# A dense mixture-of-experts layer: weighing the activations ahead of the second matmul, with half-precision parts for two of four token groups

### What is the reference?

```python
logits = xf @ router_w
probs = softmax(logits); topw, topi = top_k(probs, 2)
combine = zeros((n, 8)).at[arange(n)[:, None], topi].add(topw)
h = silu(einsum('nd,edf->nef', xf, w1))
ye = einsum('nef,efd->ned', h, w2)
routed = einsum('ne,ned->nd', combine, ye)
gate, up = halves(xf @ shared_gate_up)
shared = sigmoid(xf @ shared_gate_w) * (silu(gate) * up @ shared_down)
out = x + routed + shared            # 2048 tokens, D = F = 128, float32
```

### Which lines change?

In groups 1 to 3 the weights of a group are turned (`turn_comb`), written to DRAM and read back spread over all partitions (`spread`), one 128x512 tile `bc` per expert. SiLU leaves its result in PSUM, and VectorE multiplies it by `bc` into `hh` (`multiply`). The second layer then has the layer's weights as its stationary operand and 512 tokens as the moving one, with features on the partitions of the result, and sums all nine experts in one PSUM bank (`mixed_down`). The sum is copied to SBUF, turned back by four transposes and added to the input (`copy_back`, `turn_back`, `add_back`). In group 1 the second layer stays float32. In groups 2 and 3 it is made of three half-precision products: the high part of `hh` comes from ScalarE for even and from VectorE for odd experts, the low part is GpSimd's, through three buffers. The routing of group 3 is done earlier, and together with that of group 2. `hidden` waits for `mul_ready` where it waited for `silu_ready`, as the bank is now free after the product.

```diff
+        qflat = qblk[:, :].rearrange("p k a h s -> p (k a h s)")
+        bc = qflat[:, 0:2 * NS * WIDE].bitcast(f32).rearrange("p (e w) -> p e w", e=NS)
+        hl = qflat[:, 2 * NS * WIDE:(2 * NS + 6) * WIDE].rearrange("p (k u w) -> p k u w", k=3, u=2)
+        yT = qflat[:, (2 * NS + 6) * WIDE:(2 * NS + 8) * WIDE].bitcast(f32)
+        cT = wk[:, :].rearrange("p n s -> p (n s)")[0:NS, 0:WIDE]
+        w22 = w1[:, :].rearrange("p n d -> p (n d)")[:, 0:NS * D].bitcast(f16)\
+            .rearrange("p (u e d) -> p u e d", u=2, e=NS)
+        xnT = (xnT2[:, 0], xnT2[:, 1], xnT2[:, 0],
+               gl[:, 0:2 * WIDE].bitcast(f16).rearrange("p (u w) -> p u w", u=2))
+        combs = nc.dram_tensor("combs", (NF, NS, WIDE), f32, kind="Internal").ap()
...
+            def spread(f):
+                sp.wait_ge(combT_copied, f)
+                sp.dma_start(combs[f], cT).then_inc(combs_out, 16)
+                sp.wait_ge(combs_out, 16 * f)
+                for e in range(NS):
+                    if f == 1:
+                        sp.wait_ge(scores_done, TPB * (B - 3 + e // 4))
+                    else:
+                        sp.wait_ge(mul_ready, NS * (f - 2) + e + 1)
+                    sp.dma_start(bc[:, e], combs[f, e:e + 1].to_broadcast([P, WIDE])).then_inc(bc_in[e], 16)
...
+            spread(1)
             store(0)
+            spread(2)
+            spread(3)
...
+            def w2_planes():
+                pool.wait_ge(ffn_in, 16 * 4)
+                pool.wait_ge(w1_lo, W1P)
+                link(G.tensor_copy(w22[:, 0], w2[:, :, :]))
+                G.tensor_tensor(w22[:, 1], w2[:, :, :], w22[:, 0], ALU.subtract).then_inc(w2_split, 1)
+
+            def hidden_low(f, e):
+                n = NS * (f - 2) + e
+                if e % 2:
+                    pool.wait_ge(hi_odd, (NS // 2) * (f - 2) + e // 2 + 1)
+                else:
+                    pool.wait_ge(hi_even, (NS - NS // 2) * (f - 2) + e // 2 + 1)
+                G.tensor_tensor(hl[:, n % 3, 1], hh[:, e], hl[:, n % 3, 0], ALU.subtract).then_inc(lo_ready, 1)
...
+            w2_planes()
+            for f in range(2, NF):
+                for e in range(NS):
+                    hidden_low(f, e)
...
             def silu(f, e):
                 act.wait_ge(hid_done, NH * f + e + 1)
-                if f >= 1:
-                    act.wait_ge(down_done, NS * (f - 1) + e + 1)
-                A.activation(hh[:, e], pH[e % 2][:, :], ACT.Silu).then_inc(silu_ready, 1)
+                A.activation(pH[e % 2][:, :] if f else hh[:, e], pH[e % 2][:, :], ACT.Silu).then_inc(silu_ready, 1)
+
+            def comb_copy(f):
+                act.wait_ge(combT_done, f)
+                if f >= 2:
+                    act.wait_ge(combs_out, 16 * (f - 1))
+                A.copy(cT, pX[0:NS, :]).then_inc(combT_copied, 1)
+
+            def hidden_high(f, e):
+                n = NS * (f - 2) + e
+                act.wait_ge(mul_ready, NS * (f - 1) + e + 1)
+                if n >= 3:
+                    act.wait_ge(down_done, NS * 2 + n - 2)
+                A.copy(hl[:, n % 3, 0], hh[:, e]).then_inc(hi_even, 1)
+
+            def copy_back(f):
+                act.wait_ge(down_done, NS * (f + 1))
+                if f >= 2:
+                    act.wait_ge(turned, f - 1)
+                if f < NF - 1:
+                    A.copy(yT, pO[f % 2][:, :]).then_inc(yT_ready, 1)
+                else:
+                    A.copy(yT[:, 0:S], pO[f % 2][:, 0:S]).then_inc(yT_ready, 1)
+                    A.copy(yT[:, S:2 * S], pO[f % 2][:, S:2 * S]).then_inc(yT_half, 1)
...
             normalise_again(6)
             silu(1, 3)
+            normalise_again(7)
             silu(1, 4)
-            normalise_again(7)
+            xn_high(3)
             silu(1, 5)
             exp_table()
             router_exp(2)
+            router_exp(3)
             silu_table()
             silu(1, 6)
+            comb_copy(2)
             silu(1, 7)
             silu(1, 8)
-            xn_high(3)
+            comb_copy(3)
             silu(2, 0)
             silu(2, 1)
+            copy_back(1)
+            hidden_high(2, 0)
             silu(2, 2)
             silu(2, 3)
+            hidden_high(2, 2)
...
+                elif f == 0:
+                    pe.wait_ge(silu_ready, e - 1)
                 elif e >= 2:
-                    pe.wait_ge(silu_ready, NS * f + e - 1)
+                    pe.wait_ge(mul_ready, NS * (f - 1) + e - 1)
+                elif f == 1 and e == 0:
+                    pe.wait_ge(silu_ready, NS)
+                elif f == 1:
+                    pe.wait_ge(up_ready, 1)
                 elif e == 0:
-                    pe.wait_ge(silu_ready, NS * f)
+                    pe.wait_ge(gated, f - 1)
                 else:
-                    pe.wait_ge(up_ready, f)
+                    pe.wait_ge(mul_ready, NS * (f - 1))
                 for i, (u, v) in enumerate(PAIR):
-                    ins = pe.matmul(pH[e % 2][:, :], w12[:, u, e], xnT2[:, f % 2, v],
+                    ins = pe.matmul(pH[e % 2][:, :], w12[:, u, e], xnT[f][:, v],
                                     start=(i == 0), stop=(i == 2))
                 ins.then_inc(hid_done, 1)
...
+            def mixed_down(f, e):
+                out = pO[f % 2]
+                if e == 0:
+                    if f == 1:
+                        pe.wait_ge(acc_ready, E)
+                    elif f == 2:
+                        pe.wait_ge(acc_ready, NS)
+                        pe.wait_ge(w2_split, 1)
+                    else:
+                        pe.wait_ge(yT_ready, f - 2)
+                if f == 1:
+                    pe.wait_ge(mul_ready, e + 1)
+                    ins = pe.matmul(out[:, :], w2[:, e], hh[:, e], start=(e == 0), stop=(e == E))
                 else:
+                    n = NS * (f - 2) + e
+                    pe.wait_ge(lo_ready, n + 1)
+                    for i, (u, v) in enumerate(PAIR):
+                        ins = pe.matmul(out[:, :], w22[:, u, e], hl[:, n % 3, v],
+                                        start=(e == 0 and i == 0), stop=(e == E and i == 2))
+                ins.then_inc(down_done, 1)
+
+            def turn_comb(f):
+                pe.wait_ge(comb_ready, f + 1)
+                if f >= 2:
+                    pe.wait_ge(lg_ready, NF)
+                    pe.wait_ge(combT_copied, f - 1)
+                for t in range(GRP):
+                    ins = pe.transpose(pX[0:NS, t * P:(t + 1) * P], comb[:, f % 2, t, :], ident)
+                ins.then_inc(combT_done, 1)
+
+            def turn_back(f):
+                pe.wait_ge(yT_ready, f)
+                if f == 1:
                     pe.wait_ge(ct_ready, TPB * B)
+                elif f == 2:
+                    pe.wait_ge(y_ready, B)
+                else:
+                    pe.wait_ge(acc_ready, NS + 1)
+                for t in range(GRP):
+                    if f == NF - 1 and t == TPB:
+                        ins.then_inc(turned, 1)
+                        pe.wait_ge(yT_half, 1)
+                        pe.wait_ge(acc_ready, NS + 2)
+                    ins = pe.transpose(back_bank(f, t)[:, t * P:(t + 1) * P], yT[:, t * P:(t + 1) * P], ident)
+                ins.then_inc(turned, 1)
...
             hidden(1, 3)
             down(1, 0)
             hidden(1, 4)
+            down(1, 1)
             hidden(1, 5)
-            down(1, 1)
             down(1, 2)
+            xn_turn(3)
+            down(1, 3)
             hidden(1, 6)
-            down(1, 3)
+            logits(3)
+            down(1, 4)
             hidden(1, 7)
-            xn_turn(3)
-            down(1, 4)
+            down(1, 5)
+            turn_comb(2)
+            down(1, 6)
             hidden(1, 8)
-            down(1, 5)
+            turn_comb(3)
+            down(1, 7)
             hidden(1, 9)
-            down(1, 6)
             hidden(2, 0)
-            down(1, 7)
             hidden(2, 1)
-            logits(3)
             down(1, 8)
-            down(2, 0)
             hidden(2, 2)
             hidden(2, 3)
+            down(2, 0)
+            turn_back(1)
+            hidden(2, 4)
             down(2, 1)
-            hidden(2, 4)
+            hidden(2, 5)
...
+            def multiply(f, e):
+                n = NS * (f - 1) + e
+                dve.wait_ge(silu_ready, NS * f + e + 1)
+                dve.wait_ge(bc_in[e], 16 * f)
+                if f < 3:
+                    dve.wait_ge(down_done, NS * (f - 1) + e + 1)
+                else:
+                    dve.wait_ge(lo_ready, NS * (f - 3) + e + 1)
+                ins = V.tensor_tensor(hh[:, e], pH[e % 2][:, :], bc[:, e], ALU.mult)
+                if e == E:
+                    ins.then_inc(gated, 1)
+                    dve.wait_ge(gated, f)
+                    dve.wait_ge(hid_done, NH * (f + 1))
+                    ins = V.tensor_tensor(hh[:, e], pH[1][:, :], hh[:, e], ALU.mult)
+                ins.then_inc(mul_ready, 1)
+
```

(185 more changed lines are left out.)

48 lines of the change are left out of this document (30 added, 18 removed).

### What does the profiler show before the change?

How to read it: one execution, slowest core, us unless ns; L and a number is a source line. 1 busy time by engine, 2 the same in 40 slices (tenths; PEclk the granted TensorE clock), 3 DMA queues, 4 the chain that set the end, 5 groups by cost and what they waited for, 6 DMA issues and landing times. The chain is left out here.

```text
span 153.9 us, 4090 instructions
## 1 busy us (share of the span) xinstructions
PE 130.5 (85%) x1379; PEld 95.3 (62%) x1379; DVE 132.2 (86%) x511; ACT 82.2 (53%) x159; POOL 63.4 (41%) x129
## 2 busy tenths in 40 slices
PE   0384593579999998799999999978999999999991
PEld 0263483435775665355687767756777878778770
DVE  4699999679598889999989999999999997796773
ACT  3269198468044116727899805795873244744320
POOL 8319326198988568975923122426200000000000
PEclk9999567559999879999999999999999999999999
DMA  4999366021111002000000000000200020002002
GB/s 145 286 271 229 71 169 159 12 44 33 19 38 42 9 18 51 8 8 0 0 4 6 0 0 4 0 0 0 75 0 0 2 72 0 2 0 72 0 0 68
DMA packets 13284, 7.38 MB, mean 48 GB/s; under 512 B 1696, under 2 KB 12976, under 8 KB 13264
## 3 DMA queue, kind: packets, MB, share of 16 engines
q1 hardware_dynamic: 12816, 6.83, 18.2%
q10 hardware_dynamic: 448, 0.30, 0.6%
HBM read 4.83 MB, written 1.05 MB: 38 GB/s over the span
## 5 line engine op out<-in xcount | busy, mean ns | idle before, releaser
L1500 DVE SCALAR_TENSOR_TENSOR xs<-bank,comb,xs 128x128 f32<-128x128 f32 x128 | 35.9, 342 | 5.5 <-PE bank L1015 5.4
L1015 PEld LDWEIGHTS bank<-w,hh 128*128 128x128 f32 x280 | 35.5, 191 | 6.4 <-issue 1.6
L1015 PE MATMUL bank<-w,hh 128*128 128x128 f32 x280 | 37.3, 278 | 0.6 <-DVE xs L1500 0.4
L996 PE MATMUL bank<-xnT,w 128*128 128x512 f16 x120 | 31.5, 379 | 0.9 <-DVE hh L1481 0.9
L653 ACT ACTIVATE hh<-bank 128x512 f32<-128x512 f32 x36 | 21.0, 594 | 19.6 <-PE bank L996 19.4
L960 PEld LDWEIGHTS bank<-vx,ct 64*64 64x64 f32 x512 | 16.2, 134 | 4.3 <-issue 2.7
L960 PE MATMUL bank<-vx,ct 64*64 64x17 f32 x512 | 17.8, 208 | 0.2 <-DVE ct L1336 0.2
L996 PEld LDWEIGHTS bank<-xnT,w 128*128 128x128 f16 x120 | 11.3, 98 | 8.2 <-issue 1.7
L409 POOL TENSOR_TENSOR kw<-vx,tok 128x128 f32<-128x128 f32 x32 | 12.6, 425 | 5.8 <-DVE tok L1326 3.4
L916 PE MATMUL bank<-qblk,kT 128*64 128x512 f16 x96 | 14.2, 410 | 0.6 <-issue 0.4
L1336 DVE SCALAR_TENSOR_TENSOR ct<-bank,dd 128x512 f32<-128x512 f32 x16 | 10.9, 685 | 2.0 <-PE bank L916 1.6
(11 more groups left out here) (135 smaller groups left out, 232.6 us busy)
## 6 DMA issues: line engine op xcount, KB each, us to landing
xs<-in_x SPq DMA_DIRECT2D x4, 256.0 KB, 5.7
cx<-in_ctx SPq DMA_DIRECT2D x4, 256.0 KB, 6.0
qblk<-qT SPq DMA_DIRECT2D x32, 32.0 KB, 2.0
w<-in_w SPq DMA_DIRECT2D x2, 512.0 KB, 4.5
mr<-in_mr SPq DMA_DIRECT2D x2, 384.0 KB, 7.1
out<-xs SPq DMA_DIRECT2D x3, 256.0 KB, 2.3
gl<-in_gl SPq DMA_DIRECT2D x1, 384.0 KB, 5.3
mr<-pm SPq DMA_DIRECT2D x12, 8.0 KB, 1.9
```

Source lines behind the costliest of these rows:

```text
L996: ins = pe.matmul(pH[e % 2][:, :], w12[:, u, e], xnT2[:, f % 2, v], start=(i == 0), stop=(i == 2))
L1015: ins = pe.matmul(pO[n % 2][:, t * P:(t + 1) * P], hh[:, e, t * P:(t + 1) * P], w2[:, e], start=True, stop=True)
L1500: ins = V.scalar_tensor_tensor(ob[:, a], src[:, t * P:(t + 1) * P], comb[:, f % 2, t, e:e + 1], (ob if e else x2)[:, a], ALU.mult, ALU.add)
```

### How fast was the old version?

| | |
|---|---|
| time, median of 3 runs (lowest to highest) | 156.95 us (156.49 to 157.02) |
| the profiled execution's own time | 155.67 us |
| its span | 153.9 us |
| TensorE matmul busy | 130.5 us (85%) |
| VectorE busy | 132.2 us (86%) |
| ScalarE busy | 82.2 us (53%) |
| GpSimd busy | 63.4 us (41%), nothing after about 110 us |
| busy in 115 to 120 us, of 5 | TensorE 4.94, VectorE 4.74, ScalarE 1.78, GpSimd 0 |
| one SiLU, 128x512 | 594 ns |
| one load of ScalarE's function table | 1283 ns |
| four transposes of 128x128 float32 | 0.60 us |
| store of 256 KB, issue to landing | 2.3 us |
| from the end of the last first-layer matmul to the end of the span | 148.0 to 153.9 us |

### What happened to the run time?

The edit cost 6.0% of the run time.

The changed kernel took 165.68 us (median of 4 runs, 165.05 to 166.65) against 156.72 us of the kernel before, timed in four runs beside it: a ratio of 1.0602, 95% interval 1.0505 to 1.07, so 9 us or 6% slower. Some executions of a kernel come out over 1.5% slower than its fastest; the medians here count them, the ratios leave them out. The executions profiled last 164.9 us in their span after and 153.9 before, 11.0 apart, as the one before was about 1 us faster than its median and the one after about 1 us slower.

The account below looks back on a forecast made before the run. TensorE was taken to bound the kernel from about 107 us; -4.3 (half-precision `down`) + 2 (turns) + 4 (group 1) + 0.5 (end) gave about +2 us, so 158.6 us, range 155.4 to 161.6.

Parts of the forecast that it names:

- TensorE bounds the kernel from about 107 us, and VectorE is relieved: Both layers: TensorE runs almost unbroken, 0.65 us `hidden` plus 0.89 us `down` per expert; VectorE's 1.12 us becomes 0.68 us.
- About 2 us of lag at the start of group 1: Group 1 start: first products queue on VectorE behind group 0's last accumulations and group 2's choosing, about 2 us.
- Another 2 us for the routing of group 3: Group 1, before expert 6's product: routing and weights take 4 to 5 us, TensorE has some 3 ready; 2 us.
- Turning the weights and the sums, 2 us, "of which two turns lie in the open": TensorE: four 0.6 us transposes per group for sums, the same for weights, some 3 us; +2 us in the sum.
- The half-precision second layer gives 4.3 us back, and GpSimd leaves no way to catch up: Groups 2 and 3: 18 `down` save 0.24 us each, 4.3 us; GpSimd's 1.2 to 1.3 us subtraction matches TensorE's pair.
- The end as long as before or 1 us longer, 0.5 us in the sum: Kernel's end: product through addition in series, 4 to 5 us before the store; +0.5 us in the sum.
- Faster, about 155 us, if VectorE's relief fills both gaps: Group 1's two gaps filled and TensorE the bound to the end: about 155 us; faster by over 0.3% given 0.27.

### Why was the prediction right in direction and wrong in size?

The main cause: in group 1 TensorE waited for the products that the change puts between SiLU and the second layer. With these products left out of group 1 the kernel took 158.76 us instead of 165.68; the kernel before took 156.72. That is 6.9 of the 9.0 us (a ratio to the kernel before of 1.0178 instead of 1.0602). Before, VectorE weighed the results behind the second layer: it emptied TensorE's banks and could run an expert or two late, and TensorE lost 0.5 us in 18.3 us of group 1. Now VectorE feeds the second layer. At the start of group 1 it is still at the last accumulations of group 0, at statistics and at routing, busy for 9.8 of ten microseconds; what was a backlog behind TensorE has become a wait ahead of it. TensorE was idle for 7.0 of 27.4 us there.

The prediction was 158.6 us, with 155.4 to 161.6 as its range. It had group 1, with waits for VectorE in it, as the place of the loss, so that its direction was no luck; it sized these waits at 4 us, and the stretch became 9.0 us longer. Its steps, one by one:

- *TensorE bounds the kernel from about 107 us, and VectorE is relieved.* The first is right before the change, but it held for that kernel only. VectorE was 1.12 us per expert behind TensorE's 1.54, and the prediction counted the product of 0.68 us as relief. Over the whole kernel VectorE's work fell by 1 us (132.2 to 131.2), but in the stretch of group 1 it rose from 17.5 to 20.6 us, 2.2 of it a routing instruction held up by GpSimd. And it is the time at which a product is ready that counts, and not how much VectorE has to do on average.
- *About 2 us of lag at the start of group 1.* This is the step that failed. The mechanism, products in line behind the last accumulations and the choosing of group 2, is what the trace shows, but the lag was 6.0 us: 4.6 us of idle TensorE (3.37, 0.82 and 0.38) and 1.4 us in which TensorE's work took longer, because it ran at half clock, 1.2 GHz, behind the long wait. The prediction named neither the clock nor the 2.2 us by which GpSimd, at work on the half-precision parts of the weights w2 (its split), held up a routing instruction of VectorE. The slowed work and the hold-up lay side by side, so that taking away one of them was worth nothing: with the split moved to a later place, and nothing else, the kernel took 166.46 us.
- *Another 2 us for the routing of group 3.* Right in size: one wait of 2.1 us, and with this routing left out the kernel took 163.54 us, 2.1 less, though the intervals of the two ratios overlap. With it and the products left out it took 157.49.
- *Turning the weights and the sums, 2 us, "of which two turns lie in the open".* Two turns at the prediction's 0.6 us make 1.2 us and not 2. In the trace four transposes added 0.44 us to the chain each time; up to the last `hidden` three such turns lie on it, one of the weights and two of the sums, 1.3 us. The other turn of weights in group 1 stands ahead of the wait of 2.1 us and cost nothing.
- *The half-precision second layer gives 4.3 us back, and GpSimd leaves no way to catch up.* An expert's `down` did fall from 0.89 to 0.65 us, and GpSimd took the forecast 1.2 us per low part. Groups 2 and 3 became only 1.7 us faster up to the last `hidden`, with 1.6 us of idle time and 0.9 us of turning back in it, and one `down` moved to the end. The sum had the gain right and left out the idle time.
- *The end as long as before or 1 us longer, 0.5 us in the sum.* 8.24 us after the last `hidden` instead of 5.89, 2.3 us longer, of which one `down` of 0.65 us is work that stood ahead of it before. With the second layer of groups 2 and 3 in float32, which needs no low part and no high part, the kernel took 166.31 us: the parts neither caused the loss nor, on the whole, gained anything that shows.
- *Faster, about 155 us, if VectorE's relief fills both gaps.* It did not; even with the products of group 1 and the routing of group 3 both left out, 157.49 us is 0.7% above the kernel before (ratio 1.0072, 1.0025 to 1.0118). So without group 1's waits the gain of groups 2 and 3 and the longer end about cancel.

Three runs show that this is not one bad place in a list. With three products placed ahead of the accumulations the kernel took 166.19 us: the wait moved to the fourth product, 4.1 us long, of which 2.3 us were again GpSimd's split holding VectorE up. With SiLU's result in SBUF, so that only the second layer waits for the product, it took 165.31 us: the wait moved to that layer. With three places reordered at once, products first, split later and expert 6 earlier, it took 162.65 us; about 3 us were a matter of order on VectorE, ScalarE and GpSimd, and 4.2 us of waiting for VectorE remained.

Two things stay open. Putting group 1 back as it was, but with the early routing of group 3, gave 172.44 us, because ScalarE then stood 8.4 us before the routing's exponential with a SiLU behind it; so what group 1 as before would give with the old routing beside groups 2 and 3 as changed was not measured. And no run took the half clock away alone: the 1.4 us are worked out from the trace, and there the third product would have been late anyway.

### What carries over to other kernels?

Moving a step of VectorE from behind a matmul to ahead of it turns a backlog into a wait: look at where VectorE stands when the first operand is needed, and count what it still has in its queue, before counting what the step itself takes. A reordering that removes one wait of an engine that is late by its whole queue may only move the wait, as it did here (166.19 us); check that there is a gap to use. And before a delay is called a loss, look at what runs beside it: here TensorE's half clock and VectorE's held-up instruction covered one another, and taking the second away alone gave nothing (166.46 us), while in a changed order it shortened a wait by 2.3 us.

### What did the runs show of the hardware?

In the changed kernel a VectorE instruction of 128x4 took 2.37 us beside GpSimd's subtraction of 128x1152, which began just ahead of it and also took 2.37; its sister, with GpSimd idle, took 0.17. Three of eight VectorE casts of 128x512 took 1.28 instead of 0.43 us beside GpSimd's low parts of 1.2 us. The products with one operand in PSUM kept their 0.69 us beside the same GpSimd work; in the run in which both operands lay in SBUF one product took 1.50 us beside GpSimd's cast of 128x1152, instead of 0.68. The Trainium skill has this in SBUF — State Buffer, Who interferes with whom: "only the shared port pair causes contention, and it's an exclusive lock". The trace agrees: in the changed kernel the held-up instructions end with GpSimd's or up to 0.3 us behind it, and the products with one operand in PSUM do not wait.

With no matmul from 107 to 109 us the granted clock of TensorE fell to 0.50, which is 1.2 GHz, between 111 and 114 us. TensorE was busy throughout 112 to 114, and the clock was back at 1.00, 2.4 GHz, from 115 us on.
